# Which engine's program ends with the wait for the last accumulating output transfers

**Profile.** One profiled execution on the slowest core, in us unless ns is written; L12 is line 12 of the kernel. 1 busy time (PEld: TensorE's weight loads), 2 busy tenths in 40 slices (PEclk: granted clock), 3 DMA queues, 4 the chain that ended last, 5 costly groups with the idle time before them and its releaser, 6 DMA issues.

```text
span 349.9 us, 6269 instructions
## 1 busy us (share of the span) xinstructions
PE 314.1 (90%) x2227; PEld 278.9 (80%) x2227; DVE 287.7 (82%) x661; ACT 190.3 (54%) x378; POOL 204.3 (58%) x260
## 2 busy tenths in 40 slices
PE   7989999998899999999999992158999999999991
PEld 7877787765689999999999881158999998999990
DVE  2889899988779888888887878678798999999960
ACT  1676665448746455666656645780426736742230
POOL 2778798843474558878888665703264624653232
PEclk9999999999999999999999995559999999999998
DMA  7970000000000306316043336301367957621222
GB/s 244 373 262 1 3 0 0 2 2 1 0 2 15 138 27 200 93 59 194 18 150 90 122 122 219 128 1 32 92 207 193 254 161 206 155 30 32 30 32 30
DMA packets 24046, 34.27 MB, mean 98 GB/s; under 512 B 1784, under 2 KB 20560, under 8 KB 23888
## 3 DMA queue, kind: packets, MB, share of 16 engines
q1 hardware_dynamic: 20112, 29.36, 25.5%
q0 software_dynamic: 3072, 4.20, 6.9%
q10 hardware_dynamic: 832, 0.32, 0.4%
HBM read 27.58 MB, written 6.29 MB: 97 GB/s over the span
## 4 chain that ended last, share of the span: by engine, by line
PE 67%; DVE 18%; POOL 6%; ACT 3%; issue 3%; DMA 1%; DVEq 0%; POOLq 0%; ACTq 0%
PE bank L986 9%; PE bank L988 8%; PE bank L987 8%; PE bank L1797 6%; PE q_banks L986 4%; PE q_banks L988 4%; PE q_banks L987 4%; PE bank L1026 4%; PE bank L1798 3%; DVE flags_all L1531 2%; PE bank L806 2%; PE q_banks L751 2%; PE bank L769 2%; POOL acc L422 1%; PE bank L1735 1%
## 5 line engine op out<-in xcount | busy, mean ns | idle before, releaser
L1871 POOL DMA_INDIRECT out_x<-ybuf,idx x16 | 26.6, 1660 | 45.8 <-DVE ybuf L1895 43.6
L1797 PE MATMUL bank<-W,h_hi 128*128 128x512 f32 x112 | 40.7, 405 | 0.1
L986 PE MATMUL bank<-H,PT_hi 128*128 128x256 f32 x128 | 36.5, 285 | 0.3
L988 PE MATMUL bank<-H,PT_lo 128*128 128x256 f32 x128 | 36.2, 283 | 0.0
L987 PE MATMUL bank<-H,PT_hi 128*128 128x256 f32 x128 | 36.2, 283 | 0.0
L1188 ACT ACTIVATE prob<-prob 128x1024 f32<-128x1024 f32 x16 | 16.9, 1059 | 35.3 <-DVE prob L1368 35.3
L1850 POOL DMA_INDIRECT xg<-xn_rows,idx x16 | 20.8, 1300 | 25.0 <-DVE idx L1928 21.0
L1827 ACT ACTIVATE hbuf<-bank,b_cols 128x256 f32<-128x256 f32 x32 | 13.4, 471 | 37.2 <-PE bank L988 37.2
L1798 PE MATMUL bank<-W,h_lo 128*128 128x256 f32 x112 | 31.4, 280 | 0.0
L1230 POOL TENSOR_TENSOR prob<-prob,rsum 128x1024 f32<-128x1024 f32 (+1 forms) x16 | 28.7, 1797 | 1.6 <-DVE rsum L1345 1.5
L986 PEld LDWEIGHTS bank<-H,PT_hi 128*128 128x128 f32 x128 | 24.5, 191 | 1.4 <-issue 0.7
(11 more groups left out here) (302 smaller groups left out, 1097.9 us busy)
## 6 DMA issues: line engine op xcount, KB each, us to landing
W_raw<-in_L_ffn_W SPq DMA_DIRECT2D x8, 1024.0 KB, 5.4
W_in<-in_L_ffn_W SPq DMA_DIRECT2D x8, 1024.0 KB, 6.4
X<-in_x SPq DMA_DIRECT2D x4, 512.0 KB, 6.5
xn_rows<-xn SPq DMA_DIRECT2D x16, 128.0 KB, 1.8
out_x<-X SPq DMA_DIRECT2D x4, 512.0 KB, 3.7
Wq<-in_L_xattn_Wq SPq DMA_DIRECT2D x1, 1024.0 KB, 11.0
Wk<-in_L_xattn_Wk SPq DMA_DIRECT2D x1, 1024.0 KB, 13.5
Wv<-in_L_xattn_Wv SPq DMA_DIRECT2D x1, 1024.0 KB, 14.8
```

The costliest lines, as they stand in the source:

```text
L986: t.matmul(out_ps, hi, rhs_hi, start=first, stop=False)
L988: return t.matmul(out_ps, lo, rhs_hi, start=False, stop=last_one)
L1797: t.matmul(v3(banks[6 + h][:], 2), h_hi[:, f, hs], W2[:, f, :, p], start=f == 0, stop=False)
L1871: g.indirect_dma_start(out_flat, bass.IndirectOffsetOnAxis(ap=idx[:, e, h:h + 1], axis=0), ybuf[:, h], None, bounds_check=last_row, oob_is ...
```

**Timings so far.**

| What | Value |
|---|---|
| Time, median of 3 runs | 352.72 us (352.69 to 355.69) |
| Profiled execution, span from first to last instruction | 349.9 us |
| TensorE busy | 314.1 us (90%) |
| VectorE busy | 287.7 us (82%) |
| GpSimd busy | 204.3 us (58%) |
| Indirect adds into `out_x`: count, busy on GpSimd | 16, 26.6 us |

**Task.**

```python
k = int(CAPACITY_FACTOR * N / E)                  # 2048 / 8 = 256 rows per expert
route_vals, routes = jax.lax.top_k(route_prob, k) # which rows, and their gates
xin = xf[routes]
h = jax.nn.gelu(jnp.einsum('ekd,edf->ekf', xin, W1) + b1[:, None, :])
out = jnp.einsum('ekf,efd->ekd', h, W2) + b2[:, None, :]
out = out * route_vals[..., None]
final = jnp.zeros((N, D)).at[routes.reshape(-1)].add(out.reshape(-1, D))
return x + final
```

**Modification.** The wait for all 16 transfers is taken from the end of GpSimd's part 4 and put at the end of SyncE's part 4. Semaphore and value are the same. The waits between experts stay where they were.

```diff
@@ def sp_part4(sp):
                 sp.wait_ge(down_full, NH * (e - PLACES + 1))
                 load_W2(sp, e)
 
+            sp.wait_ge(added, 16 * NH * E)
+
         def pe_part4(pe):
@@ def pool_part4(pool, order):
                         g.indirect_dma_start(out_flat, bass.IndirectOffsetOnAxis(ap=idx[:, e, h:h + 1], axis=0),
                                              ybuf[:, h], None, bounds_check=last_row, oob_is_err=True,
                                              compute_op=ALU.add).then_inc(added, 16)
-            pool.wait_ge(added, 16 * NH * E)
```

**Predicted.** The prediction took the leaving of the engines behind the last transfer's landing, about 3 us, as what the change can shorten. Taking off GpSimd's estimated part, about 0.8 us, it forecast 351.9 us, with a range of 350.6 to 353.0 us.

**Outcome.** The edit saved 0.56% of the run time.

The changed kernel takes 350.53 us as the median of 11 runs (350.13 to 351.3), the kernel before 352.2 us in the same comparison: 1.67 us less, a ratio of 0.9953 of the medians. The ratio taken over the single runs is 0.9944, with a 95% interval of 0.9924 to 0.9965. The forecast was 351.9 us, with a range of 350.6 to 353.0 us.

The account below looks back on a forecast made before the run.

Parts of the forecast that it names:

- Where the path lies: Behind the last indirect add: nothing before 344.50 changes, the transfer's 3.7 us stay paid, GpSimd's leaving starts some 2.2 us earlier.
- The size of GpSimd's part: At the program's end: GpSimd's own share of the time behind the landing, which is the gain, estimated at about 0.8 us.
- the 3 us behind the landing: From the last transfer's landing (about 346.7 to 346.9) to the span's end at 349.9; the gain can't exceed it.
- The rows show nothing: Behind the landing, about 3 us without listed work: the wait is released, engines leave their programs, the run ends.
- Only SyncE's leaving stands behind the landing: At the changed kernel's end: GpSimd leaves from 344.50 beside the transfer, so only SyncE leaves after the landing.
- The way to the slower side: At the program's end: GpSimd's leaving takes in its transfers anyway, SyncE adds a handover like 0.27 us, giving 353.0 us.

**Why the prediction had the place of the gain and missed its size.**

**Main cause.** GpSimd's drain at the end of the program takes 2.68 us here, and in the kernel before it could only start once the wait on GpSimd was released. With the wait on SyncE it runs beside the last transfer and ends 1.4 us behind the release and no longer 2.9 us. With the wait on SyncE kept and a second one put back on GpSimd the time returned to 352.28 us, and without the drain the kernel before took 349.24 us.

**Where the path lies: right.** The prediction held that nothing changes up to the last issue, that the transfer is paid in either form, and that the gain is what GpSimd has to do on leaving its program. The tail, the time from the last issue's start to the end of the span, fell from 6.95 to 5.47 us, and the release of the wait stayed some 3.9 us behind that start (3.85 and 3.87 us).

**The size of GpSimd's part: wrong, and the step that failed.** Of the 3 us behind the landing the prediction gave GpSimd "about 0.8 us", an estimate without a row under it. It is 2.68 us, and 1.48 us of it were gained (1.67 us by the medians). With 1.5 in place of 0.8 the sum would have been 351.2 us from the 352.72 us known then; the kernel before measured 352.2 us in the comparison with the changed one, and that half microsecond makes most of what is left to 350.53 us.

**"The rows show nothing" there, and don't split the 3 us: true of the rows read, not of the trace.** Behind 344.50 us no busy time is listed, but the trace of the kernel before held the drain with its 2677 ns from 347.0 us, under the line at which the programs are left. The views by busy time and by windows leave out sequencer instructions; the view of that one line does not.

**"Only SyncE's leaving stands behind the landing": wrong.** GpSimd's drain still ended last in the changed kernel, 1.2 us behind SyncE's. Taking it away there brought the time to 349.54 us. About half of the drain was hidden, not all. This miss pulled against the one in size: 2.68 us in place of 0.8, all of it beside the transfer as the prediction had it, would have made the sum 350.04 us. Why the drain ends so late stays open. A memset of 1.5 us on GpSimd behind the last issue, 0.96 us of it past the issue's end, left the tail at 5.42 us, so it is not one piece of GpSimd's own work from the issue's end on; 2.68 us of such work begun about 1 us behind the issue, or a tie to the landing, would fit.

**The way to the slower side** was that GpSimd's leaving takes in its transfers anyway, with a handover on SyncE on top. The first half came true in part, as the drain ended behind the landing. SyncE's handover costs little: with waits on both engines they were released together, and without GpSimd's drain the tail was 4.26 us with the wait on SyncE and 4.13 us with it on GpSimd.

The Trainium skill ("VectorE: DVE Perf Modes", section "The DRAIN you can't avoid") says that the drains which the runtime's boilerplate puts into a program's preamble and postamble are constant at about 12 ns on all five engines. The drains here stand where the kernel's own block of programs is left. SyncE's 7 ns behind a long wait is of that order; GpSimd's 2677 ns and ScalarE's 867 ns are not, and the measurement decides. The Trainium skill ("Perfetto Trace Analysis", section "Sequencer-only Instruction (DRAIN, etc)") says that the row of such an instruction begins when its semaphores are satisfied and it starts to execute. The trace agrees: the changed kernel's drain begins at 343.4 us, with no wait of its own and 0.2 us before the last issue that it has to see through. So its 5455 ns are no measure of its work.

**What to carry to other kernels.**

An engine's leaving is work too: put the last wait on an engine whose drain is short, and let the one with the long drain go early. Where GpSimd issues many transfers, ask for the row of its drain at the end, and give it a drain in an idle gap before: in the kernel before, one drain ahead of the last expert, in 5.4 us in which GpSimd was idle, took the kernel from 352.4 to 349.67 us with the wait still on GpSimd. Before an empty stretch at the end is shared out by estimate, look up the instructions of the line at which the programs are left.

**What the runs showed of the hardware.**

GpSimd's drain took 2677 ns after 32 indirect transfers of 128 rows, 215 ns after two, 49 ns after none, all with every transfer landed: about 82 ns for each transfer since the drain before. SyncE's took 7 ns in the same place.

While the last transfer is under way the drain takes longer. In three runs (the changed kernel, the kernel before with a drain between the last issue and the wait, and the changed kernel with a memset behind the last issue) it ended 3.6 to 3.7 us behind the end of the last issue. Whether that is tied to the landing, 1.4 us ahead of it, or to a start about 1 us behind the issue, stays open: the transfer landed equally far behind its issue in all three, and no run here moved the one against the other. A fourth drain beside a transfer, the one put ahead of the last expert, had 30 transfers behind it and ended 3.5 us behind the issue and 1.3 us behind the landing, some 0.1 us sooner by either measure; at 82 ns each two transfers fewer make 0.16 us.
